# Second attention: one query projection per step, two steps ahead of its scores, in place of a first-come order

### Which function is being tuned?

```python
q_hk = (hidden_q @ Wq.T).reshape(b, s, H, K)          # H = 16 heads
q_big = jnp.einsum('bshk,hkq->bshq', q_hk, w_kc_q)
q_r = jnp.einsum('bshq,hqr->bhsr', q_big, W_qr)
k_r = jnp.einsum('bld,hdr->bhlr', kv_rope, W_kr)
scores = jnp.einsum('bhsr,bhlr->bhsl', q_r, k_r)
attn = jax.nn.softmax(scores, axis=-1)
ctx_c = jnp.einsum('bhsl,bld->bhsd', attn, kv_rope)
ctx_lat = jnp.einsum('bhsd,hkd->bshk', ctx_c, w_kc_kv)
out = ctx_lat.reshape(b, s, H * K) @ Wo.T
...
x = x + _L1_xattn_ref(_layernorm(x, axis=-1), ctx_512, ...)
x = x + _L1_ffn_ref(_layernorm(x, axis=-1), ...)
```

### Which lines change?

The table becomes the plain order of batches and pairs. Each step g up to 29 makes the query of step g + 2, on TensorE and ScalarE alike, and steps 30 and 31 make none; queries 0 and 1 are made ahead of the loop as before. Steps 2 to 5 thus lose one query each, and steps 26 to 29 have one that they had not; the number of queries stays 32. The first transposes of the feed-forward, which write bank 6, wait for the last query's eviction.

```diff
-def query_order():
-
-    order = [(0, 0), (0, 1)]
-    for g in range(STEPS):
-        if g + 2 < AH // 2:
-            order.append((0, g + 2))
-        if g >= 2 and (g - 2) // 8 + 1 < B:
-            order.append(((g - 2) // 8 + 1, (g - 2) % 8))
-    return {q: n + 1 for n, q in enumerate(order)}
-
-
-QUERY = query_order()
+QUERY = {divmod(n, AH // 2): n + 1 for n in range(STEPS)}
...
             def ff_in_transposes(n, g, first=False):
 
                 pe.wait_ge(f_q1, n + 1)
+                pe.wait_ge(q_evac, STEPS + 1)
...
                 if g < STEPS:
                     att_scores(g)
-                if (0, g + 2) in QUERY:
-                    att_queries(0, g + 2)
-                if g >= 2 and ((g - 2) // 8 + 1, (g - 2) % 8) in QUERY:
-                    att_queries((g - 2) // 8 + 1, (g - 2) % 8)
+                if g + 2 < STEPS:
+                    att_queries(*divmod(g + 2, AH // 2))
...
                 if g < STEPS:
                     att_exp(g, 0)
-                if (0, g + 2) in QUERY:
-                    att_query_evac(0, g + 2)
-                if g >= 2 and ((g - 2) // 8 + 1, (g - 2) % 8) in QUERY:
-                    att_query_evac((g - 2) // 8 + 1, (g - 2) % 8)
+                if g + 2 < STEPS:
+                    att_query_evac(*divmod(g + 2, AH // 2))
```

### What does the profiler show before the change?

The page is one execution under the profiler, slowest core; times in us unless marked ns, Lnnn a source line. Parts: engine busy times, 40 slices in busy tenths (PEclk is TensorE's granted clock), DMA queues, the critical chain, the costliest instruction groups (busy, mean ns, idle before and its releaser), DMA issues.

```text
span 542.2 us, 9670 instructions
## 1 busy us (share of the span) xinstructions
PE 465.8 (86%) x3221; PEld 302.3 (56%) x3228; DVE 314.8 (58%) x954; ACT 271.4 (50%) x698; POOL 212.8 (39%) x369
## 2 busy tenths in 40 slices
PE   3897888888877998788987879999999987889995
PEld 2554555555433444555764546766766754556663
DVE  5887665567564564664641545546545458269863
ACT  1677766767433334223464545546536525335552
POOL 1677545555232235564410423424424334123221
PEclk9999999999898997999996999999999989999998
DMA  8996000000011923889450000000000000000000
GB/s 217 349 215 205 1 2 2 2 1 21 21 37 42 243 60 83 207 207 231 74 160 8 0 1 1 3 0 2 2 1 1 2 0 2 1 0 21 10 22 30
DMA packets 34577, 33.69 MB, mean 62 GB/s; under 512 B 5888, under 2 KB 32864, under 8 KB 34272
## 3 DMA queue, kind: packets, MB, share of 16 engines
q1 hardware_dynamic: 30224, 28.14, 18.5%
q0 software_dynamic: 3072, 4.33, 4.4%
q10 hardware_dynamic: 1232, 0.60, 0.4%
HBM read 26.44 MB, written 6.62 MB: 61 GB/s over the span
## 4 chain that ended last, share of the span: by engine, by line
PE 68%; DVE 12%; ACT 9%; issue 8%; POOL 1%; DMA 1%; ACTq 0%; DVEq 0%
PE bank L947 6%; PE bank L975 6%; PE bank L998 5%; PE bank L987 5%; PE bank L962 5%; PE bank L1042 5%; PE bank L828 4%; PE bank L642 3%; PE bank L718 3%; PE bank L1064 3%; PE bank L603 2%; PE bank L852 2%; DVE work L1512 2%; PE bank L662 2%; PE bank L766 2%
## 5 line engine op out<-in xcount | busy, mean ns | idle before, releaser
L1994 POOL TENSOR_SCALAR work<-work,R 128x256 f32<-128x256 f32 x128 | 59.0, 479 | 108.8 <-DVE R L1784 108.8
L1326 ACT ACTIVATE work<-bank,nmx 128x256 f32<-128x256 f32 x128 | 59.5, 475 | 55.3 <-DVE nmx L1772 55.3
L1932 POOL TENSOR_SCALAR work<-work,M 128x256 f32<-128x256 f32 x128 | 60.4, 488 | 38.7 <-DVE M L1512 38.6
L1772 DVE TENSOR_REDUCE nmx<-bank 128x2 f32<-128x512 f32 x64 | 41.1, 684 | 25.2 <-PE bank L975 24.9
L1512 DVE CUSTOM_DVE_ANT_0 work<-bank,Nw 128x256 f32<-128x256 f32 x128 | 46.5, 419 | 12.8 <-PE bank L610 12.4
L1145 ACT ACTIVATE bank<-bank 128x512 f32<-128x512 f32 x64 | 34.5, 584 | 23.2 <-PE bank L610 22.9
L947 PE MATMUL bank<-arena,Nw 128*128 128x256 f32 x128 | 38.7, 428 | 6.6 <-ACT work L1312 5.9
L1778 DVE COPY arena<-bank 128x256 f32<-128x256 f32 x32 | 13.6, 423 | 52.6 <-PE bank L987 52.3
L975 PE MATMUL bank<-work 64*128 64x256 f32 x256 | 42.3, 420 | 1.0 <-ACT work L1326 0.8
L642 PE MATMUL bank<-ident,work 128*128 128x128 f32 x256 | 36.8, 282 | 5.7 <-issue 5.4
L987 PE MATMUL bank<-arena,kvr 128*64 128x256 f32 x256 | 34.7, 391 | 6.0 <-DVE arena L1764 4.8
(11 more groups left out here) (215 smaller groups left out, 899.0 us busy)
## 6 DMA issues: line engine op xcount, KB each, us to landing
work<-in_wg SPq DMA_DIRECT2D x16, 176.0 KB
work<-in_wu SPq DMA_DIRECT2D x16, 176.0 KB
work<-in_wd SPq DMA_DIRECT2D x16, 176.0 KB
ysum<-eoS SPq DMA_DIRECT2D x18, 128.0 KB, 10.0
arena<-in_wq SPq DMA_DIRECT2D x1, 2048.0 KB, 10.8
arena<-in_woT SPq DMA_DIRECT2D x1, 2048.0 KB, 17.3
arena<-in_kcqT SPq DMA_DIRECT2D x1, 1536.0 KB, 20.4
Pw<-in_w13T SPq DMA_DIRECT2D x4, 352.0 KB, 6.5
```

The source lines that it names most:

```text
L1326: act.activation(E2[:, g % 2, t, h, :], bank[h][:, t * S:(t + 1) * S], ACT.Exp, bias=nmx[:, g % 2, t, h:h + 1], accum_out=S2[:, g % 2, t, ...
L1932: pool.tensor_scalar(L[:, i % 4, t, :], L[:, i % 4, t, :], -1.0, M[:, i % 4, t:t + 1], ALU.mult, ALU.add).then_inc(d_ready, 1)
L1994: pool.tensor_scalar(E2[:, g % 2, t, h, :], E2[:, g % 2, t, h, :], R2[:, g % 2, t, h:h + 1], 1.0, ALU.mult, ALU.mult).then_inc(en2_ready, 1)
```

### What were the times without the change?

| what | value |
|---|---|
| time, median of 3 | 554.14 us (542.95 to 558.54) |
| profiled execution | 544.01 us, span 542.2 us |
| granted TensorE clock, mean | 0.968 |
| PE busy | 465.8 us (86%) |
| DVE / ACT / POOL busy | 58% / 50% / 39% |
| queries: L947, matmul records | 128, 38.7 us busy |
| first and last query matmul (L947) | 288.0 and 425.8 us |

### Faster or slower?

Change in run time: -1.1%.

Over 20 runs each, the kernel takes 540.03 us (median; 534.93 to 554.43) where the kernel before takes 545.94 us (541.05 to 558.9). The ratio is 0.9891, with a 95% interval of 0.9864 to 0.9918: about 1.1%, or 5.9 us, faster. The profiled execution after took 536.85 us, span 535.0 us, with a mean clock of 0.968, as before.

A forecast was written before the change was run, and what follows sets the result against it. TensorE was taken to bound the second attention's middle, the one query bank its steps 2 to 5. A gain of 6.5 us minus 2.5 us gave 4 us less: about 540 to 550 us, forecast 546, range 537 to 556 eight times in ten.

The forecast's parts named there:

- Three regimes: Second attention: TensorE sets the middle (4.29 us a step), the query bank steps 2 to 5 (6.7), TensorE has gaps last.
- The sum: Whole kernel: 6.5 us gained in the early steps minus 2.5 us paid in the late steps, 4 us less.
- The early gain: Steps 2 to 5 without their second query: 9.6 us at the middle's pace, put at about 6.5 us.
- The late cost: Steps 26 to 29 with the moved queries: 1.1 us for step 26, 1.4 us for steps 27 to 29.
- The slower rival: Early steps give back almost nothing, late queries delay the feed-forward: about 5 us more, near 559 us; over 2% slower: 0.07.

### Why was the prediction right, and where a step of it missed?

**What made the kernel faster.** The main cause is the query bank. In steps 2 to 5 the second query could not be written until ScalarE had emptied the one bank, and ScalarE did that only after the first head's exponentials; behind the second query waited the context product, and ScalarE in turn waited for that query ahead of the second head's exponentials. With the order of before kept and only the second query put into another bank, the stretch from the scores of step 2 to those of step 26, at the full clock, fell from 126.82 to 120.55 us: 6.27 us of the 8.95 us that the change wins there (117.87 us). The other 2.68 us fit the second query's own products, gone from steps that TensorE then bounds: two queries one behind the other take 1.92 us where one takes 1.06, so four of them are 3.4 us, less some of what is said below on the scores of steps 4 and 6. In the changed kernel, making each early query twice through the one bank took the stretch from 117.87 back to 126.83 us.

**Three regimes: right.** The prediction read the middle as TensorE's (4.29 us a step) and the early steps as held by the query bank (6.7 us). It put TensorE's waits for that bank at four, 4.3 us in all; but one of these (0.56 us) lies ahead of the loop and the wait of step 5 (1.60 us) behind the window that was read, and in steps 2 to 5 there are four of 5.36 us. The sum did not use this number. After the change the scores of steps 4 and 6 start 8.78 us apart, 4.39 us a step, and TensorE is busy in all of it.

**The early gain, 6.5 us: too small.** It was the term that was mis-sized; it measured 8.88 us (8.95 from the scores of step 2 on, at the full clock). The full step down to the middle's pace had been put at 9.6 us, and then about 3 us were taken off because VectorE adds expert rows in steps 2 and 4. Once the second query is gone the additions lie in slack for the most part, as VectorE is busy 6.17 us of the 8.78 us of steps 4 and 5. What they cost is, by the trace, that the scores of steps 4 and 6 take 1.52 us in place of 1.06, 0.9 us together: the step before each has its maxima behind the additions, so its exponentials, for which these scores wait, come late. No run without the additions tests this.

**The late cost, 2.5 us: the size about right, one of its reasons not.** Leaving the last four queries out of the changed kernel shortened the late steps from 41.00 to 38.99 us at the full clock, so they cost 2.0 us. Step 26 was to pay its query in full, 1.1 us; from its scores to the end of its context product it takes 10.20 us with the query and 9.34 without, 0.9 us. For steps 27 to 29 the prediction allowed 1.4 us and named the evictions ahead of the second head's exponentials; it measured 1.15 us. What it passed over is the wait that the diff adds: the feed-forward's first transposes wait for the last query's eviction. With these transposes in another bank the late steps take 40.08 us, so that wait is 0.9 us, and all the rest of steps 27 to 29 is 2.01 - 0.86 - 0.92 = 0.2 us.

**The sum and the time.** Forecast 4 us less, measured about 5.9 us less (ratio 0.9891, 0.9864 to 0.9918), and inside 2%, which had the largest chance. At one clock the traces give 8.9 - 2.0 = 6.9 us, which the interval (about 4.5 to 7.4 us) holds. The forecast of 546 us lay 6 us above the measured 540.03 us, inside the range. Some 4 us of that were the base: the three executions of before had a median of 554.14 us and the forecast, 4 us less than a base of 550, stood between the lowest and that median, but twenty executions had 545.94 us. The range of 19 us, about as wide as the spread of before, would have held without any gain too, so that the time fell inside it says little; the mechanism is borne out by the stretches.

**The slower rival did not happen.** It had the early steps held by maxima and exponentials, so that they would give back almost nothing. After the change the profile shows TensorE busy for 17.79 of the 17.89 us of steps 2 to 5: scores, query, context product, transposes, and again. Exponentials hold the scores of step 2, as they did before (1.92 us in both), and by the trace those of steps 4 and 6 by 0.46 us each.

### What carries over to other kernels?

A second product into a bank whose eviction stands behind other work of its engine can cost far more than its own time: here 2.2 us for 1.06 us of products. So before moving work out of a crowded step, look at whether a free bank gives the same; here that alone gave 6.27 of the 8.95 us of the early gain and cost the late steps nothing, where the moved queries cost them 2.0 us, so that at one clock it is worth 6.3 us against 6.9 us. When work is moved to a later place with gaps, cost it by the waits that it fills (3.0 of 4.2 us here) and then look in the diff for the new wait that the later place needs; here that was nearly half of what was paid (0.92 of 2.01 us).

### What was not expected of the hardware?

The place where TensorE fell to the lower clock level moved, though what the falls cost did not. Before, it fell in the late attention (mean 0.96 over that stretch, 1.6 us lost); after, the late attention ran at 1.00, and the fall came in the feed-forward behind a gap of 2.15 us, where a product of 3.58 us took 5.03 us (1.7 us lost with its transposes). The same gap before, of the same product, was followed by no fall.

It is tempting to say that the moved queries kept TensorE busy enough in the late steps. The runs speak against it: the changed kernel without its last four queries has the waits of before there (4.8 us for VectorE's eviction), yet its late steps ran at 1.00 too, and in its feed-forward the same product behind the same gap took 5.27 us:

```profile
478.35 2.15 issue
480.50 0.85 PE bank L1045 x6
481.34 5.27 PE bank L1032 x24
```

Of the six profiles, the two with the order of before fell in the late steps (0.96) and the four made from the changed kernel in the feed-forward (0.95). What decides between the two places stays open. A comparison of the late steps alone, 40.59 to 41.00 us, would have called the moved queries nearly free; their price at one clock is 2.0 us.
